# Three of four gate comparisons on ScalarE in every chunk of the second graph-attention layer

### What does this kernel compute?

```python
f1, f2 = Wh @ a1, Wh @ a2
e = leaky_relu(f1[:, None] + f2[None, :])        # 4096 x 4096
e = where(adj == 0, -inf, e)
h_prime = softmax(e, axis=1) @ Wh
```

### What does the change do?

In the second layer, ScalarE makes comparisons 1, 2 and 3 of every chunk and VectorE comparison 0 alone, as both layers did in their first panel before. The semaphore on which VectorE tells that its share is made is raised after comparison 0. The first layer is untouched.

```diff
                     wait_alone(act, m1_ready, PANELS * w + j - 1)
-                act_gate(w, j, (1, 2, 3) if first else (2, 3)).then_inc(gates_last, 1)
+                act_gate(w, j, (1, 2, 3) if first or layer == 1 else (2, 3)).then_inc(gates_last, 1)
...
                             dve.wait_ge(m1_ready, PANELS * w + j)
-                        alone = first and nj > 0
+                        alone = layer == 1 or first and nj > 0
                         made = gate(nw, nj, (0,))
                         if alone:
                             made.then_inc(gates, 1)
```

### What does the profiler show before the change?

How to read it: one execution, slowest core, us unless ns; L and a number is a source line. 1 busy time by engine, 2 the same in 40 slices (tenths; PEclk the granted TensorE clock), 3 DMA queues, 4 the chain that set the end, 5 groups by cost and what they waited for, 6 DMA issues and landing times.

```text
span 700.9 us, 17238 instructions
## 1 busy us (share of the span) xinstructions
PE 619.0 (88%) x5932; PEld 531.5 (76%) x5932; DVE 568.1 (81%) x1424; ACT 466.4 (67%) x737; POOL 304.6 (43%) x423
## 2 busy tenths in 40 slices
PE   3648899999999999695999999989998989999980
PEld 3537788888888888694788888878787877788860
DVE  5889998898988976878987868797877887757494
ACT  2979888688777873368777575647677546665540
POOL 3721345244343310220032146566766617777771
PEclk9969999999999999897999999999999999999996
DMA  9976797998989700000060041030100216452445
GB/s 163 100 76 59 76 78 74 99 79 78 92 77 96 61 12 0 0 1 18 1 78 16 1 137 34 22 94 26 29 24 8 62 47 155 115 130 67 154 131 165
DMA packets 48946, 47.87 MB, mean 68 GB/s; under 512 B 7493, under 2 KB 42133, under 8 KB 48885
## 3 DMA queue, kind: packets, MB, share of 16 engines
q0 software_dynamic: 22464, 25.08, 31.9%
q1 hardware_dynamic: 25270, 20.44, 12.2%
q10 hardware_dynamic: 1152, 1.57, 0.8%
HBM read 84.74 MB, written 12.66 MB: 139 GB/s over the span
## 4 chain that ended last, share of the span: by engine, by line
PE 45%; issue 3%; ACT 2%; DVE 2%; DMA 1%; POOL 1%; DVEq 0%; ACTq 0%; POOLq 0%
PE PS L1314 31%; PE PS L1729 5%; PE PS L1755 5%; PE PS L1723 1%; PE PS L1698 1%; POOL ys L1671 1%; PE PS L1749 1%; PE PS L1341 1%; ACT work L254 1%; DVE X L1911 1%; DMA V<-ys 1%; ACT turned L473 0%; PE PS L492 0%; DMA ys<-work,mask 0%; PE PS L506 0%
## 5 line engine op out<-in xcount | busy, mean ns | idle before, releaser
L1314 PE MATMUL PS<-V,work 128*128 128x258 f16 x4048 | 457.6, 274 | 30.4 <-DVE work L1205 14.9
L1314 PEld LDWEIGHTS PS<-V,work 128*128 128x128 fp8e4 x4048 | 393.5, 98 | 92.8 <-issue 38.1
L254 ACT ACTIVATE work<-s_row,s_big 128x512 uint8<-128x512 f32 (+1 forms) x270 | 213.1, 862 | 77.4 <-DVE work L1200 70.9
L1200 DVE TENSOR_TENSOR work<-mask,work 128x512 uint32<-128x512 uint32 x128 | 95.2, 744 | 58.8 <-PE PS L1314 45.7
L246 DVE TENSOR_SCALAR work<-s_row,neg_s 128x512 uint8<-128x512 f32 (+1 forms) x242 | 137.9, 571 | 0.0
L210 POOL DMA_DIRECT2D raw<-in_adj x128 | 70.8, 557 | 108.0 <-DVE turned L219 90.8
L1222 DVE TENSOR_TENSOR work<-mask,work 128x512 uint32<-128x512 uint32 x126 | 93.4, 741 | 0.1
L582 POOL DMA_INDIRECT xs<-mask x56 | 62.6, 1118 | 33.5 <-DVE mask L574 16.9
L1511 POOL TENSOR_TENSOR work<-work 128x258 f32<-128x258 f32 x56 | 44.4, 803 | 71.3 <-ACT work L1359 67.9
L1359 ACT ACTIVATE work<-PS,AC 128x258 f32<-128x258 f32 x128 | 52.0, 475 | 33.9 <-PE PS L1314 30.1
L228 ACT ACTIVATE mask<-turned 128x2048 uint16 (+2 forms) x36 | 61.5, 1712 | 8.7 <-DVE turned L219 8.7
(11 more groups left out here) (214 smaller groups left out, 583.7 us busy)
## 6 DMA issues: line engine op xcount, KB each, us to landing
raw<-in_adj POOLq DMA_DIRECT2D x128, 128.0 KB, 6.3
mask<-xs SPq DMA_DIRECT2D x70, 64.5 KB, 1.9
s_row<-s_rows SPq DMA_DIRECT2D x14, 256.0 KB, 3.2
V<-ys SPq DMA_DIRECT2D x7, 512.0 KB, 5.0
X<-in_x SPq DMA_DIRECT2D x8, 256.0 KB, 5.0
mask<-in_L_ffn_W SPq DMA_DIRECT2D x2, 1024.0 KB
out_x<-X ACTq DMA_DIRECT2D x24, 64.0 KB
xs<-raw SPq DMA_DIRECT2D x2, 516.0 KB
```

Source lines behind the costliest of these rows:

```text
L254: last = nc.scalar.activation(gate8[j % 2][:, :, s], s1_row[:, w % 2, :], ACT.Relu, scale=BIG, bias=s2_big[:, SUB * j + s:SUB * j + s + 1])
L1200: nc.vector.tensor_tensor(m1, adj_w, gate8[j % 2].rearrange("p i s -> p (i s)").bitcast(U32), ALU.bitwise_and).then_inc(m1_ready, 1)
L1314: last = nc.tensor.matmul(acc(ib, m), lhs[:, s, ib * P:ib * P + P], V[m][:, SUB * j + s, :], start=(j == 0 and s == 0), stop=(j == PANELS ...
```

### How long did it take before?

| | us |
|---|---|
| median of 3 runs | 704.46 (702.91 to 705.36) |
| the profiled execution: its time, its span | 702.61, 700.9 |
| TensorE matmuls busy | 619.0 (88%) |
| VectorE busy | 568.1 (81%) |
| ScalarE busy | 466.4 (67%) |
| GpSimd busy | 304.6 (43%) |

### What happened to the run time?

The kernel now needs 0.82% more time.

| | before | after |
|---|---|---|
| median, us | 704.18 (702.91 to 705.36, 4 runs) | 709.50 (709.03 to 710.53, 4 runs) |
| profiled execution: its time, its span | 702.61, 700.9 | 709.37, 707.7 |
| VectorE busy | 568.1 | 532.7 |
| ScalarE busy | 466.4 | 504.0 |
| TensorE matmuls busy | 619.0 | 618.0 |

The ratio after to before is 1.0082, with a 95% interval of 1.0068 to 1.0095: the kernel became 5.3 us slower.

A forecast was written before the change was run, and what follows sets the result against it. TensorE was taken to bound the second attention layer. Six routed panel starts at 1.5 us lose 9 us, less 1 to 2 us from VectorE, about 7.5 us slower: 712 us, range 705 to 719.

The forecast's parts named there:

- TensorE bounds the layer: Second attention layer: in 198 us, TensorE's main matmuls are busy 176.3 us and sat idle before them only 9.3 us.
- what it waits for at a panel's start sets the loss: Routed panel starts: four more comparisons, 3.2 us, in ScalarE's fixed list delay the emptied sums and copied logits TensorE awaits.
- row block 1 would be emptied about 0.9 us later: Routed panel starts: of 3.2 us added, a wait absorbs about 1.1 and smaller waits 0.6; this emptying comes 0.9 later.
- the logits copied about 1.5 us later: Routed panel starts: the copy, with no slack before it, comes 1.5 us later, and with it TensorE's block 0 second half.
- The size of the loss, put at 9 us: Starts of the six routed panels, 2 to 7: 6 x 1.5 = 9 us lost, as TensorE has nothing to put in between.
- The gain, put at 1 to 2 us: Seven later panels: VectorE loses 56 comparisons, 33 us, almost none of it on the path; 1 to 2 us credited.
- the dropped comparison comes after m2: VectorE, later panels: the next m1 then mostly waits for TensorE to free the ring, so little is gained.
- The prediction's counter-case: Late VectorE causes TensorE's 9.3 us idle; lighter, it saves 5; panel starts lose only 2: 701.5 us; faster given 0.12.
- its other half, a loss of only 2 us: Counter-case at panel starts: ScalarE runs far enough ahead at most of them to lose only 2 us.
- the forecast of 7.5 us: Whole kernel: 9 us lost at six routed panels, less 1 to 2 us from VectorE, about 7.5 us slower.

### Why was the prediction right, and which terms were off?

Here a panel's start is the stretch from the last matmul of the panel before it to its own first full chunk, and its body is the rest. VectorE makes TensorE's operands with an AND (m1) and then an XOR (m2).

**The main cause.** The added comparisons on ScalarE stand, at each routed panel's start, ahead of two things that TensorE waits for: the sums that ScalarE empties (row block by row block) and the routing logits that it copies. With all the change's comparisons kept, but those of chunk 2 moved behind the emptyings and those of chunk 3 behind the logits copy, the kernel took 696.65 us, against 709.50 with the change and 703.5 to 704.2 before. With the change in the chunks of the panel's start alone it took 711.73 us, in the other chunks alone 700.25 us.

**TensorE bounds the layer; what it waits for at a panel's start sets the loss.** Right. The prediction said that row block 1 would be emptied about 0.9 us later and the logits copied about 1.5 us later in each of panels 2 to 7. Counted from the end of panel 4's matmuls, the emptying moved by 0.71 us and the copy by 1.65 us. The starts of panels 3 to 7 grew by 1.63 to 1.65 us each, near the 1.5 us of the forecast.

**The size of the loss, put at 9 us, was too small.** Measured: 11.0 us over the six routed starts, and 1.33 us in panel 1. The forecast took one panel's start for all. Panel 2's grew by 2.87 us. TensorE stood there before its first attention matmuls for 0.84 us before and for 2.49 us after, 1.65 us more, as in the other panels. The rest came behind the wait, as TensorE's timelines before (first line) and after (second line) show:

```profile
386.01 3.04 PE L1314 MATMUL PS<-V,work 128*128 128x258 f16 x24 [0.84 <-ACT work L1359]
388.37 4.26 PE L1314 MATMUL PS<-V,work 128*128 128x258 f16 x24 [2.49 <-ACT work L1359]
```

The same 24 matmuls took 3.04 us before and 4.26 us after. The busy times by stretch of the kernel after (columns: stretch, length, TensorE, its weight loads, VectorE, ScalarE, GpSimd, granted clock, DMA share, GB/s) show why:

```profile
385.40:388.30 2.90, 0.47 (x9) 0.29 (x6) 1.69 (x3) 2.82 (x6) 0.64 (x2) 0.94 0.00 0
388.30:389.60 1.30, 1.24 (x6) 0.89 (x7) 0.00 (x0) 1.30 (x3) 1.02 (x2) 0.50 0.00 0
389.60:392.40 2.80, 2.80 (x19) 2.16 (x18) 0.00 (x0) 2.64 (x4) 0.26 (x1) 0.68 0.00 0
392.40:393.60 1.20, 1.20 (x23) 1.01 (x21) 0.00 (x0) 0.20 (x1) 0.00 (x0) 1.00 0.00 0
```

After a stretch in which TensorE was busy for only 0.47 of 2.90 us, its granted clock was 0.50, that is 1.2 GHz, and it was back at 1.00 by 392.4. In this panel the wait was followed by a second loss: 4.26 - 3.04 = 1.2 us. The length of the wait alone doesn't foretell it. With the change in the chunks of the panel's start alone, TensorE stood for 2.88 us at the same place and its clock stayed at 1.00; at the start of panel 7, after a wait of 1.85 us, the clock fell (columns as above, first panel 2, then panel 7 of that kernel):

```profile
389.40:392.20 2.80, 2.80 (x29) 2.38 (x30) 0.00 (x0) 2.80 (x5) 1.21 (x2) 1.00 0.00 0
551.00:555.50 4.50, 4.47 (x31) 3.34 (x32) 1.34 (x5) 3.99 (x7) 2.33 (x4) 0.62 0.06 17
```

**The gain, put at 1 to 2 us, was the term furthest off.** It measured 5.0 us in the bodies of panels 4 to 7, and 4.7 us between the medians (703.47 to 698.79) where VectorE's second comparison was simply left out. The prediction held that the dropped comparison comes after m2, and that m1 then mostly waits for TensorE. That is so in most chunks, but not where the idle time was. In panels 5 and 6 TensorE stood for 1.60 and 1.59 us because m1 took 3.69 us beside a run of three GpSimd subtractions (0.69 us alone). With the change both waits are gone. The prediction's counter-case, in which about 5 us of the idle time ahead of the matmuls were VectorE's to save, was right on this term; its other half, a loss of only 2 us, was not.

Of the 1.75 us that each of these two panels gained, two parts can be told apart. With the change in chunks 4 to 7 alone, the run of three stayed whole, and a body became 0.6 us shorter. With the change in chunks 0 to 3 alone the run was broken, and a body became the full 1.75 us shorter. In these two panels of all six kernels traced, GpSimd reached the run 8.95 to 9.43 us after the panel's first full chunk where the run broke, and 10.22 to 10.81 us where it stayed whole. What advances GpSimd was not isolated.

The Trainium skill, page SBUF — State Buffer, section Who interferes with whom, says that a VectorE instruction with two SBUF inputs contends with a GpSimd instruction that reads SBUF. The trace agrees: m1 has two such inputs, the subtractions read SBUF, and in each of the five times that m1 met a whole run of three it ended 0.56 or 0.57 us after the run (498.95 and 498.38 us in the kernel before).

**The total.** An additional 12.4 us were lost and 5.0 us gained, where 9 and 1 to 2 were forecast. The two misses lie on opposite sides, so the forecast of 7.5 us came near the measured 5.3 us (6.8 between the profiled spans) in part by luck.

### What carries over to other kernels?

Work that is moved to a less busy engine is priced where that engine's program order puts it ahead of something that the bounding engine waits for, not by the engine's share of busy time; 28 comparisons in the middle of the panels were free here, and as many at their starts cost the whole loss. If a move loses there, try the order before giving the move up: the same comparisons in the other order made the kernel about 7 us faster than before. The other order without the move was not run, so how much of the 7 us belongs to the order alone is open; the starts became 3.4 us shorter than before in all. And look at each long instance of a usually short operation: a median of 0.69 us hid the two of 3.69 us that TensorE waited for.

### What did the runs show of the hardware?

A wait of 2.49 us on a nearly idle TensorE was followed by matmuls at a granted clock of 0.50 at first, 4.26 us for 24 in place of 3.04; with the change in chunks 0 to 3 alone, a wait of 2.88 us at the same place was followed by a clock of 1.00. And three GpSimd subtractions back to back (3.38 us) held one VectorE AND until 0.57 us after their end (3.69 us in place of 0.69), whereas with a gap of 0.68 us ahead of the third, in the kernel with the change, the AND took 0.94 us and the XOR behind it 1.64 us, and TensorE didn't stand at all.
